# The mix stage written out chunk by chunk, with attention's output transposed in place, h2's transposition one slot later and the first expert's operand split moved into the mix

## The diff under test

The copy `oc` and its DMAs are gone: TensorE transposes chunks straight from `att_o`. Both first loads of x go out first, and `w_a` after the two small constants; VectorE waits for the constants only where it uses them. The loop is written out as ten slots with constant indices on every engine. TensorE transposes, and ScalarE copies out, h2 of chunk s-2 rather than s-1 in slot s. `cut_x(0, 0)` moves from the head of the expert stage to VectorE's slot 8 of the mix, and its tiles and semaphores are shared between the stages.

```diff
                  w1_p=[weights(f"w1_{part}", [P, HALF, HID], F32R) for part in ("hi", "lo")],
-                 w2_p=[weights(f"w2_{part}", [P, HK, D], F32R) for part in ("hi", "lo")])
-        for name in ("w1_in", "w2_in", "w1_hi", "w1_lo", "w2_hi", "w2_lo"):
+                 w2_p=[weights(f"w2_{part}", [P, HK, D], F32R) for part in ("hi", "lo")],
+                 xe_p=[weights(f"xe_{part}", [P, HALF, 2, CW // 2], F32R) for part in ("hi", "lo")])
+        for name in ("x_hi", "x_lo", "w1_in", "w2_in", "w1_hi", "w1_lo", "w2_hi", "w2_lo"):
...
-    oc = sb("oc", [P, 2, TILES, D])
...
-    passed_dve, passed_pool, passed_sp = sem("m_passed_dve"), sem("m_passed_pool"), sem("m_passed_sp")
-    w_in, x_in, o_in = sem("m_w_in"), [sem("m_x_in0"), sem("m_x_in1")], [sem("m_o_in0"), sem("m_o_in1")]
+    w_in, x_in = sem("m_w_in"), [sem("m_x_in0"), sem("m_x_in1")]
...
-    def slots(engine, slot):
-
-        for s in range(2):
-            slot(0, s)
-        with engine.Fori(0, 2) as i:
-            for off in (2, 3):
-                slot(i, off)
-        for s in range(6, SLOTS):
-            slot(0, s)
+    def there(c):
+        return 0 <= c < CHUNKS
+
+    def slots(slot):
+        for s in range(SLOTS):
+            slot(s)
 
...
-            def load_o(i, off):
-                if off >= 2:
-                    sp.wait_ge(oT_ps, HALF * (i * 2 + off - 1))
-                    alone(sp, passed_sp)
-                sp.dma_start(oc[:, off % 2, :, :], a["att_o"][:, bass.ds((i * 2 + off) * TILES, TILES), :])\
-                    .then_inc(o_in[off % 2], 16)
-
-            def load_x(i, off):
-                if off >= 2:
-                    sp.wait_ge(x1_done, FREE + 2 * (i * 2 + off - 1))
-                    alone(sp, passed_sp)
-                sp.dma_start(xs[:, off % 2, :, :],
-                             a["x"][0, bass.ds((i * 2 + off) * CW, CW), :].rearrange("(t p) d -> p t d", p=P))\
-                    .then_inc(x_in[off % 2], 16)
-
-            load_o(0, 0)
-            load_x(0, 0)
-            sp.dma_start(w_a[:, :, :], a["attnT"].rearrange("(h p) n -> p h n", p=P)).then_inc(w_in, 16)
+            def load_x(c):
+                if c >= 2:
+                    sp.wait_ge(x1_done, FREE + 2 * (c - 1))
+                sp.dma_start(xs[:, c % 2, :, :], a["x"][0, c * CW:(c + 1) * CW, :].rearrange("(t p) d -> p t d", p=P))\
+                    .then_inc(x_in[c % 2], 16)
+
+            load_x(0)
+            load_x(1)
             sp.dma_start(ab_col[:, :], a["attnb"]).then_inc(w_in, 16)
             sp.dma_start(ln_col[:, :], a["lnsb"]).then_inc(w_in, 16)
-            load_o(0, 1)
-            load_x(0, 1)
+            sp.dma_start(w_a[:, :, :], a["attnT"].rearrange("(h p) n -> p h n", p=P)).then_inc(w_in, 16)
             sp.dma_start(e["w1_s"][:, :, :], a["w1"][0].rearrange("(h p) n -> p h n", p=P)).then_inc(e["w1_in"], 16)
             sp.dma_start(e["w2_s"][:, :, :], a["w2"][0].rearrange("(k p) n -> p k n", p=P)).then_inc(e["w2_in"], 16)
-            with sp.Fori(0, CHUNKS // 2 - 1) as i:
-                for off in (2, 3):
-                    load_o(i, off)
-                    load_x(i, off)
+            for c in range(2, CHUNKS):
+                load_x(c)
             for par in range(2):
-                sp.wait_ge(o_in[par], 16 * CHUNKS // 2)
                 sp.wait_ge(x_in[par], 16 * CHUNKS // 2)
...
-            def turn_o(i, off):
-                pe.wait_ge(o_in[off % 2], 16 * (i + off // 2 + 1))
-                if off:
-                    pe.wait_ge(oT_ev, HALF * (i * 2 + off))
-                if off >= 3:
-                    pe.wait_ge(xa_done, FREE + HALF * (i * 2 + off - 3))
-                turn(i, off, O_BANKS, oc[:, off % 2], oT_ps)
-
...
+            def turn_o(c):
+                if c:
+                    pe.wait_ge(oT_ev, HALF * c)
+                if c >= 3:
+                    pe.wait_ge(xa_done, FREE + HALF * (c - 3))
+                turn(O_BANKS, a["att_o"][:, c * TILES:(c + 1) * TILES, :], oT_ps)
...
-                back = (i, off - 2)
-                if there(*back):
-                    pe.wait_ge(xn_done[1], FREE + TILES * (i * 2 + off - 1))
-                    pe.wait_ge(x3T_ev, FREE + HALF * (i * 2 + off - 2))
-                    turn(*back, X3_BANKS, xn[:, 1, off % 2], x3_ps)
-                if there(i, off + 1):
-                    turn_o(i, off + 1)
-                if there(i, off - 1):
-                    pe.wait_ge(h2_done, i * 2 + off)
-                    if off >= 2:
-                        pe.wait_ge(h2T_ev, HALF * (i * 2 + off - 1))
-                    turn(i, off - 1, H_BANKS, h2[:, (off - 1) % 2], h2_ps)
-                if there(*back):
+                if there(back):
+                    pe.wait_ge(xn_done[1], FREE + TILES * (back + 1))
+                    pe.wait_ge(x3T_ev, FREE + HALF * back)
+                    turn(X3_BANKS, xn[:, 1, s % 2], x3_ps)
+                if there(s + 1):
+                    turn_o(s + 1)
+                if there(back):
+                    pe.wait_ge(h2_done, back + 1)
+                    if back:
+                        pe.wait_ge(h2T_ev, HALF * back)
+                    turn(H_BANKS, h2[:, back % 2], h2_ps)
                     pe.wait_ge(w_in, 48)
-                    pe.wait_ge(x3T_ev, FREE + HALF * (i * 2 + off - 1))
-                    if there(i, off + 1):
-                        pe.wait_ge(oT_ev, HALF * (i * 2 + off + 2))
+                    pe.wait_ge(x3T_ev, FREE + HALF * (back + 1))
+                    if there(s + 1):
+                        pe.wait_ge(oT_ev, HALF * (s + 2))
                     for m in range(HALF):
-                        if not there(i, off + 1):
-                            pe.wait_ge(xa_done, FREE + HALF * (off - 3) + m + 1)
+                        if not there(s + 1):
+                            pe.wait_ge(xa_done, FREE + HALF * (back - 1) + m + 1)
                         for h in range(HALF):
...
+            def slot(s):
+                back = s - 2
+                if there(back):
+                    act.wait_ge(at_ps, FREE + HALF * back)
...
-                if there(i, off + 1):
-                    take_o(i, off + 1)
-                if there(i, off - 1):
-                    if off >= 2:
-                        act.wait_ge(xa_done, FREE + HALF * (i * 2 + off - 2))
+                if there(s + 1):
+                    take_o(s + 1)
+                if there(back):
+                    if back >= 2:
+                        act.wait_ge(xa_done, FREE + HALF * (back - 1))
                     for h in range(HALF):
-                        act.wait_ge(h2_ps, HALF * (i * 2 + off - 1) + h + 1)
-                        nc.scalar.activation(h2T[:, (off - 1) % 2, h, :], bank(H_BANKS[h]), ACT.Copy)\
-                            .then_inc(h2T_ev, 1)
...
+                        act.wait_ge(h2_ps, HALF * back + h + 1)
+                        nc.scalar.activation(h2T[:, back % 2, h, :], bank(H_BANKS[h]), ACT.Copy).then_inc(h2T_ev, 1)
+                if there(s):
+                    if s >= 2:
...
+                if s == SLOTS - 4:
...
-                if off == SLOTS - 3:
...
-            take_o(0, 0)
+            take_o(0)
             act.wait_ge(w_in, 48)
-            slots(act, slot)
+            slots(slot)
...
-            dve.wait_ge(w_in, 48)
...
+                if there(back):
+                    dve.wait_ge(w_in, 48)
+                    dve.wait_ge(h2T_ev, HALF * (back + 1))
...
                         nc.vector.scalar_tensor_tensor(
-                            out=xaT[:, bass.ds(i * 2 + off - 2, 1), m, :].rearrange("p o s -> p (o s)"), in0=bank(O_BANKS[m]),
-                            scalar=ab_col[:, m:m + 1], in1=h2T[:, par, m, :], op0=ALU.add, op1=ALU.add)\
+                            out=xaT[:, back, m, :], in0=bank(O_BANKS[m]),
+                            scalar=ab_col[:, m:m + 1], in1=h2T[:, back % 2, m, :], op0=ALU.add, op1=ALU.add)\
...
+                if s == SLOTS - 2:
+                    dve.wait_ge(xa_done, FREE + HALF * (CHUNKS // 2 + 1))
+                    tokens = xaT.rearrange("p (m c) h s -> p m c h s", m=2)[:, :, 0, :, 0:CW // 2]
+                    hi, lo = [part[:, :, :, :].rearrange("p h m s -> p m h s") for part in e["xe_p"]]
+                    nc.vector.tensor_copy(hi, tokens).then_inc(e["x_hi"], 1)
+                    dve.wait_ge(e["x_hi"], 1)
+                    nc.vector.tensor_tensor(lo, tokens, hi.bitcast(F32), ALU.subtract).then_inc(e["x_lo"], 1)
+
+            slots(slot)
...
                                                 ALU.subtract).then_inc(e_lo, 1)
```

More of the change, by code:

```diff
@@ L1081, in mix_block @@
     SLOTS = CHUNKS + 2
-    def there(i, off):
-        return not isinstance(i, int) or 0 <= off < CHUNKS
-    def slots(engine, slot):
-        for s in range(2):
-            slot(0, s)
-        with engine.Fori(0, 2) as i:
-            for off in (2, 3):
-                slot(i, off)
-        for s in range(6, SLOTS):
```

(174 more changed lines are left out.)

## What the kernel has to compute

```python
h = _layernorm(x) * (1 + ca) + sa
x = x + ga * attention(h)                 # 16 heads, causal, rope, then Wo: "x1"
h = _layernorm(x) * (1 + cb) + sb         # "h2"
x = x + gb * ffn(h)

def ffn(flat):                            # flat is h2
    xn = layernorm(flat) * ln_scale + ln_bias        # "x3"
    x_attn = xn @ attn_w.T + attn_b + flat           # "xa"
    xe = x_attn.reshape(2, 8, 256, 256)              # fixed blocks of tokens for 8 experts
    h = gelu(xe @ w1 + b1)
    eo = (h @ w2 + b2).reshape(4096, 256)
    return gelu(eo @ next_w.T + next_b)
```

## Baseline

| | |
|---|---|
| time, median of 3 | 1950.3 us (1945.34 to 1957.52) |
| profiled execution, its own time | 1948.73 us |
| its span | 1946.9 us |
| mean granted TensorE clock, share of full | 0.959 |
| attention's last write to att_o (L984) begins | 1623.91 us |
| first DMA of the mix is issued | 1624.62 us |
| Wo product (L1156) of chunks 0 to 7 begins | 1630.71, 1638.98, 1650.77, 1662.94, 1673.10, 1683.23, 1693.39, 1703.61 us |
| last write to xaT (L1287) begins | 1731.12 us |
| first expert product (L1389) begins | 1734.55 us |
| TensorE busy, 1640 to 1710 us | 61.37 of 70 us, granted clock 0.95 |
| GpSimd busy, 1640 to 1710 us | 54.62 of 70 us |
| TensorE busy, 1735 to 1946 us | 203.69 of 211 us, granted clock 0.99 |

### One profiled run, no edit

One profiled execution on the slowest core, in us unless ns is written; L12 is line 12 of the kernel. 1 busy time (PEld: TensorE's weight loads), 2 busy tenths in 40 slices (PEclk: granted clock), 3 DMA queues, 4 the chain that ended last, 5 costly groups with the idle time before them and its releaser, 6 DMA issues. The chain is left out here.

```text
span 1946.9 us, 37065 instructions
## 1 busy us (share of the span) xinstructions
PE 1836.1 (94%) x13224; PEld 967.9 (50%) x13224; DVE 1658.6 (85%) x2905; ACT 1384.2 (71%) x2739; POOL 243.4 (13%) x219
## 2 busy tenths in 40 slices
PE   7847999999999999999999999999999997979998
PEld 4525443443544444354544445445444424658886
DVE  5977999999998999999899999999999901648886
ACT  3422666668786888888788888877888895765653
POOL 4730000000000000000000000000000002754442
PEclk9975999999998999999999999999999998999999
DMA  5863000000103000000300000010000004212330
GB/s 172 240 176 86 19 19 19 19 19 1 29 2 91 10 10 10 10 11 2 83 18 10 10 10 7 7 51 18 2 2 2 2 2 147 76 52 98 108 108 33
DMA packets 58668, 87.05 MB, mean 45 GB/s; under 512 B 9412, under 2 KB 31428, under 8 KB 58504
## 3 DMA queue, kind: packets, MB, share of 16 engines
q1 hardware_dynamic: 58504, 84.83, 14.9%
HBM read 58.19 MB, written 20.97 MB: 41 GB/s over the span
## 5 line engine op out<-in xcount | busy, mean ns | idle before, releaser
L968 DVE TENSOR_REDUCE mx<-banks 128x1 f32<-128x512 f32 (+3 forms) x2304 | 1317.0, 638 | 74.8 <-PE banks L876 54.2
L938 ACT ACTIVATE prob<-banks 128x512 f32<-128x512 f32 (+3 forms) x2304 | 1121.7, 592 | 260.8 <-PE banks L860 183.3
L876 PE MATMUL banks<-k_aug,q_aug 48*128 48x512 f32 (+3 forms) x2304 | 716.0, 443 | 36.1 <-POOL later_h L1006 29.6
L860 PE MATMUL banks<-q_aug,k_aug 52*128 52x512 f32 (+3 forms) x2304 | 718.7, 442 | 18.5 <-DMA q_aug<-small_rows 6.9
L860 PEld LDWEIGHTS banks<-q_aug,k_aug 52*128 52x128 f32 x2304 | 337.6, 190 | 512.5 <-ACT prob L938 406.2
L913 PE MATMUL banks<-prob,v_all 128*17 128x512 f32 (+3 forms) x4608 | 577.6, 574 | 0.4 <-ACT prob L938 0.4
L876 PEld LDWEIGHTS banks<-k_aug,q_aug 48*128 48x128 f32 x2304 | 341.1, 192 | 106.8 <-ACT prob L938 31.9
L1015 POOL CAST nm_p<-nm 128x16 fp32r<-128x16 f32 x32 | 6.8, 212 | 1386.1 <-DVE nm L974 1386.1
L913 PEld LDWEIGHTS banks<-prob,v_all 128*17 128x17 f32 x4608 | 76.8, 95 | 176.6 <-issue 136.3
L884 PEld LDWEIGHTS banks<-id_h,later_h 64*128 64x128 f32 x1024 | 133.8, 196 | 4.0
L867 PEld LDWEIGHTS banks<-later_h,id_h 64*128 64x128 f32 x1024 | 133.3, 195 | 4.5
(11 more groups left out here) (117 smaller groups left out, 1442.9 us busy)
## 6 DMA issues: line engine op xcount, KB each, us to landing
parts_scratch<-p SPq DMA_DIRECT2D x64, 256.0 KB, 4.2
w_s<-in_w SPq DMA_DIRECT2D x16, 1024.0 KB, 5.3
xs<-in_x SPq DMA_DIRECT2D x16, 512.0 KB, 4.5
q_aug<-parts_scratch SPq DMA_DIRECT2D x64, 128.0 KB, 2.5
k_aug<-parts_scratch SPq DMA_DIRECT2D x64, 128.0 KB
cs<-in_rope SPq DMA_DIRECT2D x8, 512.0 KB, 5.7
q_aug<-parts_scratch SPq DMA_DIRECT2D x64, 64.0 KB, 2.6
k_aug<-parts_scratch SPq DMA_DIRECT2D x64, 64.0 KB
```

Of the source, the lines that this page charges most:

```text
L860: mm = nc.tensor.matmul(bank(to)[:, q0:CW], keys, q_aug[rows, n % QRING, b, q0:CW], start=True, stop=True)
L876: mm = nc.tensor.matmul(bank(to)[:, 0:width], q_aug[rows, n % QRING, b, t * P:(t + 1) * P], k_aug[rows, b, key_slot(n, kc)[0], 0:width], s ...
L938: nc.scalar.activation(prob[:, s % PROBS, j, q0:CW], bank(from_bank)[:, q0:CW], ACT.Exp, scale=float(HD) ** -0.5).then_inc(act_read, 1)
L968: nc.vector.tensor_reduce(mx[:, n % QRING, r, b, t, kc:kc + 1], bank(from_bank)[:, 0:unit_width(i)], AX_X, ALU.max).then_inc(dve_read, 1)
```

## Expected

The mix lasts about 110 of 1947 us, so the change can touch little, its ends mattering more than its middle. Terms 3.4 + 2 - 1 + 2 = 6.4 us less gave 1944 us, range 1937 to 1951.

## Measured

Run time went down by 0.5%.

The changed kernel takes 1938.58 us (median of 20), the kernel before 1950.08 us (median of 20 beside it): ratio 0.995, 95% interval 0.9934 to 0.9966. The profiled execution took 1937.66 us, its span 1935.8 us, 11.1 us less than before. One execution of the 20 stood at 2720.81 us, with a granted clock of 0.552 over the whole span; it is left out of the ratio.

What follows compares the result with a forecast made beforehand.

Steps and rivals of the forecast that it cites:

- The wait for the copy: Start of the mix: without the copy, transposition of attention's output begins at about 1624.7 instead of 1628.06, 3.4 us earlier.
- The clock's part at the start: First transpositions and Wo product: if the shorter wait keeps TensorE's clock up, up to 3 us return; 2 counted.
- the fear that x would land too late: Start of the mix: the residual add must wait for x, landing near 1629, so 2 of 3 us were counted.
- the later h2 transposition: Slots 1 and 2: the 5.43 us wait for h2 goes, TensorE waits longer in slot 2; longer idling costs 1 us.
- the steady slots would not get shorter: Steady slots of 10.15 us: nothing comes back from removing the 0.42 us h2 wait, since the chain keeps its order.
- moving the split of the first expert's tokens off the path: End of the mix: cut_x leaves the path, VectorE having idle time for it in slot 8; about 2 us go.
- the harm that was feared: Strongest opposite case: fetching written-out code stalls engines and idle stretches in slots 2 and 8 halve TensorE's clock; 1954 us.
- the clock would stay up: Start of the mix: a shorter TensorE wait was supposed to keep its clock up, returning up to 3 us.

## Looking back

### Why the prediction was right, and which terms were off

The main cause is the start. Before, attention's output was copied by a DMA ahead of its transposition; TensorE waited 4.48 us for it, its clock fell to half, and eight transpositions and the first Wo product took 1.97 and 6.59 us. Transposed where it lies, the first chunk starts 3.1 us earlier and the same work takes 1.07 and 3.72 us. With the copy put back alone, and everything else of the change kept, the way through the mix (from its first DMA issue to the first expert product) took 109.67 us, as before the change (109.93; 102.96 with the change), and the time was 1.0002 of the kernel before (0.998 to 1.0024).

- The forecast was 6.4 us less, 1944 us in all. Measured: 7.0 us less in the mix by the trace, and 0.995 of the time (0.9934 to 0.9966, that is 6.6 to 12.9 us less) by the medians, 1938.58 us. Of the 11.1 us between the two profiled spans 3.5 lie in attention, which the change does not touch, and 0.6 in the experts; over eight profiled executions of all the kernels the mix began anywhere from 1612.6 to 1630.4 us. Whether anything beyond the 7 us belongs to the change stays open; 7 us lies inside the interval, near its edge.
- The wait for the copy was counted at 3.4 us and measured 3.1: right. With the first chunk alone transposed in place the clock fell nevertheless, and chunk 0's second residual addition came 3.9 us sooner, 3.1 of it by the wait. The mix as a whole was 3.2 us shorter.
- The clock's part at the start was sized at 2 us and held back by the fear that x would land too late. With the change chunk 0's second residual addition came 6.8 us sooner, so it was about 3.7 (6.8 - 3.1); the shorter transpositions and Wo product give nearly the same (8.56 - 4.79 = 3.8). x came in time: that addition, which gates the moments, ran right behind the Wo product. Throwaway transpositions in the wait of the old kernel brought the same 3.72 us for the Wo product, under the same DMA traffic, and from the first transposition of attention's output to the first expert product it was 3.7 us less (102.82 against 106.49). That kernel's time shows no gain (1.0013, 0.9986 to 1.004): its copy landed 2 us later.
- That the later h2 transposition would give nothing and cost 1 us of clock was right in sign and nearly in size. TensorE's idle time before chunk 0's normalised h2 halved the clock for three transpositions (1.97, 1.91, 1.92 us). With h2 transposed early again the clock halved all the same, but on the Wo product of chunk 2, which has time to spare, and the mix was 1.4 us shorter, 101.54 us. By these traces this part of the change loses; the times do not tell the two kernels apart.
- That the steady slots would not get shorter was right, 10.23 us against 10.15. ScalarE's x3T and oT copies gate the attn_w product, and the removed wait came back behind them as 0.48 us.
- That moving the split of the first expert's tokens off the path would give 2 us was the step that failed. Only its place on the path was priced, not what it does to its new neighbour. The mix ends when GpSimd has made the low parts of the weights; beside the split these took 10.75 us instead of 9.32, and the split itself 5.0 instead of 1.9. With the split put back alone, the stretch from the start of GpSimd's low parts to the first expert product grew by 0.5 us, from 11.20 to 11.75. The Trainium skill ("GPSIMD Engine Reference", section "Key points") says that GpSimd shares its SBUF interfaces with VectorE and contends with VectorE instructions that have two SBUF inputs or run in a 2-port mode; these rows agree, for both engines. It also says ("SBUF — State Buffer", section "SBUF: two separate sides") that the shared ports are held for a whole instruction while the other engine waits; the extra 2.0 us of the subtraction (3.26 - 1.22) is a little less than one GpSimd piece (2.33 us), and of GpSimd's four pieces only two got longer (2.36, 2.81, 3.33, 2.34 us), which agrees with that. The old trace had the price: the low-part subtraction took 1224 ns at the head of the experts and 3310 ns (median of the eight) inside them, where GpSimd works beside it (ns, lowest/median/highest):

```profile
L1551 DVE TENSOR_TENSOR xe_lo<-att_o,xe_hi x8: 1224/3310/3316, 1733.2 to 1899.4; 128x1024 fp32r<-128x1024 f32 x8
```

- Writing out the loops gave nothing: with that alone the steady slots were 10.22 to 10.23 us, looped 10.12 to 10.17. Nor did it do the harm that was feared, engines stalled by fetching the longer code: that kernel's mix took 108.92 us.

So the total was near partly by luck, because two misses cancelled: the clock gave 1.7 us more than counted, the split 1.5 us less. The terms as measured add up to 5.9 us (3.1 + 3.7 - 1.4 + 0.5). Of the other 1.1 us no run isolates the cause. The old and the new trace show where it falls: 0.6 just before chunk 0's normalised h2 is transposed (before, the slow Wo product of chunk 2, 5.04 us, stood ahead of it), 0.5 between chunk 7's Wo product and GpSimd's low parts (19.22 and 18.73 us), 0.2 before chunk 0's h2 is ready, and 0.2 lost again in the steady slots. That the clock would stay up was moreover not certain. Behind the same short wait of 1.4 us the first Wo product took 3.72 us in two profiles, 5.41 in a third and 5.94 in a fourth, and the gain of single executions varies with it.

### What to carry to other kernels

At the head of a stage, a copy whose only use is to bring data to another place in the same memory costs TensorE its wait and then its clock; price both, here 3.1 and about 3.7 us. When a wait is moved to a later slot, ask what ends last there: here one idle stretch halved the clock in either place, and the move only brought the slow work onto the path. Work moved beside GpSimd is priced with both engines' lengths from a stretch where they already run side by side.

### What the runs showed of the hardware

- The granted clock fell to 0.50 in every profile in which TensorE waited 4.4 us or more with nothing to do at the start (first Wo product 5.19 to 6.59 us). With 1.4 us of waiting it fell in two of four. Later in the mix it stayed at 1.00 over an idle stretch of 3.24 us (the changed kernel, before chunk 1's Wo product), and had fallen to 0.50 in one of 2.96 (only the first chunk in place, before h2 of chunk 0), which followed one of 2.25 with 1.1 us of work between them. So the length of the wait alone does not decide it, and what else does the runs do not show.
- A DMA of attention's output from SBUF to SBUF, 512 KB, was first used by TensorE 3.4 us after its issue in three profiles and 5.4 us in one.
- VectorE and GpSimd side by side, both subtracting tensors of SBUF: 3.26 us for 1.22 us of VectorE's work, and 10.75 us for 9.32 us of GpSimd's, beside this subtraction and the cast before it (1.76 us for 0.69).
